# Decay differences by ScalarE Relu from broadcast rows in place of TensorE segment matmuls, with separate PSUM banks for the gate and hs fills

## The edit

The cumulative sums are stored as one fp32 row per head (`cs_dram`) in place of three bf16 pieces, and also turned by TensorE once into token order (`cs_tok`). In the loop, the rows of a tile's two heads are read from DRAM, broadcast to all partitions, and ScalarE forms `Relu(cs_tok - row)` for each chunk and head, 128x128 at a time, sixteen per tile, into `em`; one Exp per batch follows in place. The segment matmuls and Abs are gone. hs fills have banks 0 and 1, gate fills banks 2 and 3. The order on ScalarE and VectorE is changed, and the per-tile parameters are read in place and no longer copied by GpSimd.

```diff
-    pieces_dram = nc.dram_tensor("cs_pieces", [HEADS, 3, T], BF16, kind="Internal").ap()
+    cs_dram = nc.dram_tensor("cs_rows", [HEADS, T], F32, kind="Internal").ap()
...
-                    dve.tensor_copy(pieces[:, 0], csT).then_inc(pieces_done, 1)
-                    dve.wait_ge(pieces_done, 1)
-                    rest = mag.rearrange("p c h -> p (c h)")
-                    link(dve.tensor_tensor(rest, csT, pieces[:, 0], ALU.subtract))
-                    dve.tensor_copy(pieces[:, 1], rest).then_inc(pieces_done, 1)
-                    dve.wait_ge(pieces_done, 2)
-                    dve.tensor_tensor(pieces[:, 2], rest, pieces[:, 1], ALU.subtract).then_inc(pieces_done, 1)
+                    dve.tensor_copy(cs_rows, csT).then_inc(cs_kept, 1)
...
+                        if f == 2:
+                            pe.wait_ge(cs_kept, 1)
+                            pe.wait_ge(m_done, TC)
+                            for c in range(TC):
+                                last = pe.transpose(bank[:, 6 + c // NC, bass.ts(c % NC, HEADS)], cs_rows[:, bass.ts(c, CH)], ident[:])
+                            last.then_inc(cs_turned, 1)
...
+            hs_bank, gate_bank = bank[:, 0:2], bank[:, 2:4]
...
+                    def cs_for(t, b):
+
+                        if t:
+                            sp.wait_ge(s[DROPS[b]], 2 * NC * t)
+                        two_heads = cs_dram[2 * t:2 * t + 2, bass.ts(b, SEQ)]
+                        sp.dma_start(rows[:, b], two_heads.partition_broadcast(P)).then_inc(rows_loaded[b], 16)
...
                         if z == 0:
                             if b == 0:
                                 pe.wait_ge(ring["lo"], t + (G + 1))
+                            after(pe, "taps", u - 2)
+                            project(pe, hs_bank[:, b], t % 2, z, b).then_inc(s["filled"], 1)
+                        else:
                             after(pe, "gate_ready", u - 2)
-                        else:
-                            after(pe, "taps", u)
-                        project(pe, proj_bank[:, b], t % 2, z, b).then_inc(s["filled"] if z == 0 else gate_filled, 1)
+                            project(pe, gate_bank[:, b], t % 2, z, b).then_inc(gate_filled, 1)
...
-                    def segs(t, b):
-
-                        u = t * 2 + b
-                        q = t % 2
-                        if b == 0:
-                            pe.wait_ge(seg_loaded[q], (t // 2 + 1) * 32)
-                        after(pe, "exp_done", u - 1)
-                        for c in range(NC):
-                            last = pe.matmul(seg_bank[:, c], seg_s[:, q, bass.ts(NC * b + c, CH)],
-                                             seg_l[:, q, :, bass.ts(NC * b + c, CH)], start=True, stop=True)
-                        last.then_inc(s["seg_full"], 1)
...
+                    def drop(t, b):
+
+                        u = t * 2 + b
+                        act.wait_ge(rows_loaded[b], (t + 1) * 16)
+                        after(act, "y_full", u - 2)
+                        for c, h in per_chunk_head(b):
+                            act.activation(em[:, b, h, c], rows[:, b, h, bass.ts(c, CH)], ACT.Relu, scale=-1.0,
+                                           bias=cs_at(t, b, c, h)).then_inc(s[DROPS[b]], 1)
+
                     def exps(t, b):
-                        u = t * 2 + b
-                        after(act, "seg_full", u)
-                        after(act, "y_full", u - 2)
-                        act.activation(seg_bank[:], seg_bank[:], ACT.Abs).then_inc(s["abs_done"], 1)
-                        after(act, "abs_done", u)
-                        act.activation(em[:, b].rearrange("p h c l -> p c h l"), seg_bank[:], ACT.Exp, scale=-1.0).then_inc(s["exp_done"], 1)
+
+                        act.wait_ge(s[DROPS[b]], 2 * NC * (t + 1))
+                        act.activation(em[:, b], em[:, b], ACT.Exp, scale=-1.0).then_inc(s["exp_done"], 1)
...
-                    silu_gate(0, 1)
                     exp_table()
-                    exps(0, 0)
-                    for n in range(1, TILES):
+                    for n in range(1, TILES + 1):
+                        for b in range(BATCH):
+                            drop(n - 1, b)
+                        if n < TILES:
+                            tap_next(n, 0)
+                        for b in range(BATCH):
+                            exps(n - 1, b)
+                        if n < TILES:
+                            tap_next(n, 1)
+                        for b in range(BATCH):
+                            first_state(n - 1, b)
                         if n + 1 < TILES:
                             act.wait_ge(gate_filled, n * 2)
                             split_hi(act, n + 1 + G, (n + 1) % 2)
-                        for b in range(BATCH):
-                            tap_next(n, b)
-                        for b in range(BATCH):
-                            first_state(n - 1, b)
-                        exps(n - 1, 1)
-                        for b in range(BATCH):
-                            silu_hs(act, n, n % 2, b)
-                        for b in range(BATCH):
-                            silu_gate(n, b)
-                        exp_table()
-                        exps(n, 0)
-                    for b in range(BATCH):
-                        first_state(TILES - 1, b)
-                    exps(TILES - 1, 1)
+                        if n < TILES:
+                            silu_hs(act, n, n % 2, 0)
+                            silu_gate(n, 0)
+                            silu_gate(n, 1)
+                            silu_hs(act, n, n % 2, 1)
+                            exp_table()
...
                         for b in range(BATCH):
                             scale_hs(n - 1, b)
+                        if n < TILES:
+                            conv(dve, n, n, 0)
                         mix(n - 1, 0)
-                        if n < TILES:
-                            for b in range(BATCH):
-                                conv(dve, n, n, b)
                         for b in range(BATCH):
                             carry(n - 1, b)
                         mix(n - 1, 1)
+                        if n < TILES:
+                            conv(dve, n, n, 1)
```

More of the change, by code:

```diff
@@ L84, in alloc @@
             return sb, pb
-        ffn_stored, pieces_stored, grow_stored = sem("ffn_stored"), sem("pieces_stored"), sem("grow_stored")
+        ffn_stored, cs_stored, grow_stored = sem("ffn_stored"), sem("cs_stored"), sem("grow_stored")
         gated_stored = [sem(f"gated_stored{b}") for b in range(BATCH)]
@@ L129, in layer_kernel @@
             w_lo = sb("w_lo", [P, 2, 2, KT, P], F32R)
-            par_now = sb("par_now", [P, 2, 2, 8])
             warm = sb("warm", [P, 1])
@@ L133, in layer_kernel @@
             dtr = sb("dtr", [P, TC, HEADS])
-            seg_s = sb("seg_s", [P, 2, T], BF16)
-            seg_l = sb("seg_l", [P, 2, 2, T], BF16)
+            cs_tok = sb("cs_tok", [P, TC, HEADS])
             _, pb = alloc(front)
             bank = pb("bank", [P, 8, SEQ])
[L138 to L144, removed]
+            par_bc = lambda z, g: par[:, (PAR_B if z else PAR_C) + g]
+            par_of = lambda t: par[:, t]
             filled2 = sem("filled2")
@@ L176, in layer_kernel @@
                 m_sb, z_sb = [cb[:, i].rearrange("p g c l -> p g (c l)") for i in range(2)]
-                pieces = sb("pieces", [P, 3, T], BF16)
                 xt = sb("xt", [P, TC, HID])
@@ L218, in layer_kernel @@
                 cst_full, dec_full = sem("cst_full"), sem("dec_full")
-                decays, pieces_done, zx_done, grow_done = sem("decays"), sem("pieces_done"), sem("zx_done"), sem("grow_done")
+                decays, cs_kept, cs_turned, zx_done, grow_done = sem("decays"), sem("cs_kept"), sem("cs_turned"), sem("zx_done"), sem("grow_done")
                 grow = sq.rearrange("p c h -> p (c h)")
+                cs_rows = mag.rearrange("p c h -> p (c h)")
                 bb = ExitStack()
@@ L243, in _ @@
                         sp.dma_start(ffn_dram[c * CH:(c + 1) * CH], m_sb[:, c]).then_inc(ffn_stored, 16)
-                    sp.wait_ge(pieces_done, 3)
-                    sp.dma_start(pieces_dram, pieces[:]).then_inc(pieces_stored, 16)
+                    sp.wait_ge(cs_kept, 1)
+                    sp.dma_start(cs_dram, cs_rows).then_inc(cs_stored, 16)
                     sp.wait_ge(grow_done, 1)
@@ L269, in _ @@
                         split_lo(pool, w, w)
[L271 to L282, removed]
                     for c in range(TC):
@@ L333, in _ @@
                         act.activation(to_end[:, b], bank[:, b, 0:(NC - 1) * HEADS].rearrange("p (c h) -> p c h", h=HEADS), ACT.Exp).then_inc(decays, 1)
-                    act.wait_ge(pieces_done, 2)
+                    act.wait_ge(cs_kept, 1)
                     act.activation(grow, bank[:, 4:6].rearrange("p b t -> p (b t)"), ACT.Exp).then_inc(grow_done, 1)
@@ L337, in _ @@
```

(105 more changed lines are left out.)

## The program it belongs to

```python
A_cs = jnp.cumsum(A_dt, axis=-1)
Lmat = jnp.exp(segsum(A_dt))            # exp(A_cs[l] - A_cs[s]) for s <= l
Gm = jnp.einsum('bclhn,bcshn->bclsh', Cc, Bc)
M = Gm * Lmat.transpose(0, 2, 3, 4, 1)
Y_diag = jnp.einsum('bclsh,bcshp->bclhp', M, X)
...
y = (Y_diag + Y_off).reshape(b, L, H, P) + D_res
scan_out = y.reshape(b, L, INTER)
xg = scan_out * jax.nn.silu(gate)
```

## Baseline

| | |
|---|---|
| time, median of 3 | 1704.06 us (1702.73 to 1704.11) |
| profiled execution | 1702.81 us, span 1701.1 us |
| busy: PE, DVE, ACT, POOL | 1654.2, 1277.8, 1026.6, 843.2 us |
| busy between 300 and 1250 us: PE, DVE, ACT, POOL | 950.0, 674.8, 649.2, 666.4 us |
| granted TensorE clock between 300 and 1250 us | 1.00 |
| ACT, mean of one: Abs and Exp, 128x1024 | 1009 and 1029 ns |
| ACT, mean of one: Silu of hs, 128x512 | 626 ns |
| ACT, from SBUF without a per-partition operand: 128x128 and 128x1024 | 314 and 1046 ns |
| DMA, mean | 110 GB/s |

### Its profile

The page is one execution under the profiler, slowest core; times in us unless marked ns, Lnnn a source line. Parts: engine busy times, 40 slices in busy tenths (PEclk is TensorE's granted clock), DMA queues, the critical chain, the costliest instruction groups (busy, mean ns, idle before and its releaser), DMA issues. The chain is left out here.

```text
span 1701.1 us, 28755 instructions
## 1 busy us (share of the span) xinstructions
PE 1654.2 (97%) x10908; PEld 1399.3 (82%) x10908; DVE 1277.8 (75%) x2068; ACT 1026.6 (60%) x1424; POOL 843.2 (50%) x572
## 2 busy tenths in 40 slices
PE   5889999999999999999999999999998899999999
PEld 4678888888888888888888888888887688888887
DVE  5888767676767677676767777676767898888896
ACT  3454467666666767666666767666666454544442
POOL 3612267676767677676767667676766100000000
PEclk9899999999999999999999999999999899999999
DMA  3031133333333323233333323333234643333321
GB/s 133 1 115 41 38 105 121 95 115 102 105 116 101 120 95 120 95 116 105 103 118 102 120 95 116 99 111 110 101 120 149 239 170 129 121 124 147 149 99 50
DMA packets 92280, 187.63 MB, mean 110 GB/s; under 512 B 7280, under 2 KB 43248, under 8 KB 89968
## 3 DMA queue, kind: packets, MB, share of 16 engines
q1 hardware_dynamic: 92144, 185.79, 32.4%
HBM read 146.70 MB, written 39.06 MB: 109 GB/s over the span
## 5 line engine op out<-in xcount | busy, mean ns | idle before, releaser
L58 PE MATMUL bank<-x_hi,w_hi 128*128 128x512 f32 x1152 | 460.4, 400 | 3.0 <-DVE bc L535 1.4
L60 PE MATMUL bank<-x_hi,w_lo 128*128 128x512 f32 x1152 | 451.3, 392 | 0.0
L59 PE MATMUL bank<-x_lo,w_hi 128*128 128x512 f32 x1152 | 450.4, 391 | 0.0
L949 DVE TENSOR_TENSOR em<-em,cb 128x1024 f32<-128x1024 f32 x128 | 232.1, 1814 | 103.6 <-ACT em L878 103.6
L535 DVE SCALAR_TENSOR_TENSOR hs<-bank,par_tile,hs 128x511 f32<-128x511 f32 (+2 forms) x384 | 286.7, 747 | 20.1 <-ACT hs L527 2.4
L1012 POOL TENSOR_TENSOR xw<-xd,to_end 128x384 f32<-128x384 f32 x128 | 104.2, 835 | 348.0 <-DVE xd L940 348.0
L58 PEld LDWEIGHTS bank<-x_hi,w_hi 128*128 128x128 f32 x1152 | 216.7, 188 | 47.7 <-issue 3.5
L60 PEld LDWEIGHTS bank<-x_hi,w_lo 128*128 128x128 f32 x1152 | 216.1, 188 | 46.0
L59 PEld LDWEIGHTS bank<-x_lo,w_hi 128*128 128x128 f32 x1152 | 216.7, 188 | 42.4
L972 DVE SCALAR_TENSOR_TENSOR yg<-hs,par_tile,bank 128x512 f32<-128x512 f32 x128 | 95.7, 747 | 198.3 <-PE bank L845 198.3
L1021 POOL TENSOR_TENSOR cg<-grow,c_ch 128x768 f32<-128x768 f32 x128 | 234.3, 1851 | 0.0
(11 more groups left out here) (170 smaller groups left out, 2950.8 us busy)
## 6 DMA issues: line engine op xcount, KB each, us to landing
grow<-cs_grow SPq DMA_DIRECT2D x128, 384.0 KB, 4.0
w_raw<-w_pairs SPq DMA_DIRECT2D x72, 512.0 KB, 4.3
gated<-yg SPq DMA_DIRECT2D x128, 256.0 KB, 2.0
g_raw<-gated SPq DMA_DIRECT2D x15, 2048.0 KB, 8.2
cb<-w_out SPq DMA_DIRECT2D x16, 1024.0 KB, 7.2
xt<-x SPq DMA_DIRECT2D x4, 512.0 KB, 5.3
x_plus_ffn<-cb SPq DMA_DIRECT2D x8, 256.0 KB, 2.1
acc<-x_plus_ffn SPq DMA_DIRECT2D x1, 2048.0 KB, 10.7
```

The source lines that it names most:

```text
L58: pe.matmul(out, a_hi, b_hi, start=first, stop=False)
L59: pe.matmul(out, a_hi, b_lo, start=False, stop=False)
L60: return pe.matmul(out, a_lo, b_hi, start=False, stop=last)
L949: dve.tensor_tensor(em[:, b].rearrange("p h c l -> p h (c l)"), em[:, b].rearrange("p h c l -> p h (c l)"), cb[:, b, q:q + 1].rearrange("p ...
```

## On the chip

The kernel now needs 1.2% less time.

The changed kernel takes 1682.06 us (median of 4, 1681.92 to 1683.44) beside 1703.39 us of the kernel before in the same job: ratio 0.9877, 95% interval 0.986 to 0.9894, so 1.2% faster. The prediction was 1731 us and slower.

What follows compares the result with a forecast made beforehand. A ScalarE-VectorE ring was taken to bound the loop: 13.05 us plus 4.8 us of Relu, 17.9 us a tile, 0.45 more than now, 29 us over 64 tiles; forecast 1731 us, range 1672 to 1768.

Steps and rivals of the forecast that it cites:

- the ring: Loop: silu of hs, table load, sixteen Relu, tap, conv 0, mix 0, carry, mix 1, conv 1 follow one another without overlap.
- TensorE was the limit: Middle stage before the change: TensorE, busy in every slice, sets the pace at 17.42 us a tile.
- what leaves it: TensorE in the loop: two groups of four segment matmuls go, 0.88 us a tile, leaving 16.54 us if TensorE stayed limit.
- the ring's length: Loop, per tile: 13.05 us before the Relu plus 4.8 us for them, 17.9 us, 0.45 more than now.
- the sign: Whole kernel: slower at 0.66, same at 0.06, faster at 0.28; the ring adds 29 us over 64 tiles.
- sixteen Relu: ScalarE in the loop: sixteen Relu at 0.30 us each take 4.8 us a tile, in place of two Abs of 1.01 us.
- two convolutions and the carry: VectorE's part of the loop: both convs and the carry take 6.46 us a tile, read from the earlier profile.
- two mixes: VectorE's part of the loop: two mixes of 1.80 us each per tile, as in the earlier profile.
- one Relu: ScalarE in the loop: 0.30 us each, from copies 0.61 us apart at 512 columns, less 384 columns at 0.8 ns.
- The strongest other outcome: Loop: Relu of 128 columns every 0.22 us, ring under TensorE's 16.6 us, whole about 1652 us; faster had 0.28.
- the front comes out even: Stage ahead of the loop: it loses the splitting of the sums and gains transposes, about even.
- the DMA: Loop: the broadcast rows read from DRAM land well ahead of their use; no size given.

## Afterwards

### Why the prediction was wrong

**Main cause of the measured outcome.** The change takes eight bf16 matmuls of 128x256 per tile from TensorE, whose floor falls from 17.42 to 16.50 us a tile, and a ring between ScalarE and VectorE (Silu, Relu and tap on the one, convolutions, carry and mixes on the other, each waiting for the one before) then holds the pace at 17.16 us. A mix is VectorE's multiplication of the decay matrix with C·B. That is 0.26 us a tile better, 16 to 17 us over 64 tiles, out of 21.3 us measured (1703.39 to 1682.06); most of the rest was won ahead of the second stage. With GpSimd's splitting of the weights moved off the ring's second mix the same kernel took 1642.56 us, and with half as many, twice as wide Relu 1643.05 us, both at 16.50 us a tile with TensorE never idle between 300 and 1250 us. No run put the shared PSUM banks or the old order back alone; TensorE had no idle time in that stretch before the change, so there was none there for the separate banks to remove.

**Right: TensorE was the limit, and what leaves it.** The removed matmuls were priced at 0.88 us a tile from their weight loads (0.44 us for four), which gave a floor of 16.54 us. The floor measured is 16.50.

**Right: the ring.** The prediction named it before any run: Silu of hs, table load, Relu, tap, then conv 0, mix 0, carry, mix 1, conv 1, in program order. The waits of the changed kernel show it (VectorE 5.1 us a tile for the tap, ScalarE 2.9 us for the convolution), and shortening either engine's part moved the time by 39 us.

**Wrong: the ring's length, and with it the sign.**

| part of the ring, us | predicted | measured |
|---|---|---|
| Silu, table load, warming | 2.06 | 2.05 |
| sixteen Relu | 4.80 | 4.68 |
| tap and handing over | 0.93 | 0.83 |
| two convolutions and the carry | 6.46 | 6.33 |
| two mixes | 3.60 | 3.27 |
| sum | 17.85 | 17.16 |

The ring was put at 17.9 us against 17.42 of before, 0.45 us slower; it is 0.26 us faster. The largest term missed is the mixes. Both were taken at the 1.80 us that they took before, but that was not the cost of the multiplication: a mix had a wait for GpSimd in it. The splitting of the weights in the kernel before:

```profile
710.59 2.41 POOL L162 TENSOR_TENSOR w_lo<-w_raw,w_hi 128x1024 fp32r<-128x1024 f32 x1
```

In four places the length of a mix is what was left of GpSimd's running instruction plus 1.07 to 1.09 us: before the change 0.73 left and 1.80 taken (mix 1 at 712.27, splitting until 713.00); after it 1.13 and 2.22; with the scaling of C held back 1.80 and 2.88; with eight Relu of 256 columns, 1.52 and 2.60. With nothing running a mix takes 1.22 us as recorded, 1.13 to the next start. The new order put mix 0 into GpSimd's pause, by 0.09 us, and mix 1 further into the splitting: 0.33 us less together. The other 0.36 us are four small terms, all of them taken too long, that add up in one direction. Neither part alone would have turned the sign: with only the mixes right the sum is 17.52 us, with only the others right 17.49, both above 17.42. The forecast difference of 0.45 us was smaller than the error of its sum, 0.7 us, so the odds of 0.66 for slower were too firm.

That this depends on GpSimd's timing was shown by moving its work alone: with the scaling of C started beside mix 0 the kernel took 1728.6 us, slower than before the change by 1.5%. That this is close to the 1731 us of the forecast is chance: one mix took 1.21 us there and the other 2.88, neither of them 1.80.

The Trainium skill, page "SBUF — State Buffer", sections "SBUF: two separate sides" and "Who interferes with whom", says that a VectorE instruction with two SBUF inputs and a GpSimd instruction that reads SBUF exclude each other, that the first to start keeps the shared port pair for its whole length, and that the other blocks. The trace agrees in both directions: the mix reads two SBUF tiles and waits as above, and two scalings that started just behind a mix took 4.55 us in place of 3.63.

**Close: one Relu.** It was estimated at 0.30 us from a row of copies with a per-partition operand, 512 columns wide; sixteen follow one another every 0.29 us, though each is recorded at 387 ns. The strongest other outcome that the prediction named, a Relu every 0.22 us, did not happen; the gain came by another road. The Trainium skill, page "ScalarE: Activation LUTs", section "What ACT_TABLE_LOAD costs", gives 280 ns plus 0.833 ns a column with one pointer operand and an overlap of 93 ns between neighbours; the estimate by it, 387 ns and one every 294 ns, agrees with the trace, 387 ns and one every 292 ns.

**Wrong: the front comes out even.** The second stage began 5.8 us earlier in the trace after (94.31 against 100.13 us). Of this, 1.1 us was there before any of the removed work had an effect: a VectorE copy ahead of it started at 40.23 against 41.34 us. Counted from that copy, the front takes 54.1 to 54.4 us in four traces of the changed front and 58.8 in the kernel before, so 4.4 to 4.7 us less. Two effects are seen: a VectorE operation took 2.30 us beside GpSimd's memsets and 0.70 without them, and the two bf16 splits that ScalarE had waited for are gone. With the removed work put back as work without a use the kernel took 1686.96 us, 4.9 more; in its trace 2.9 to 3.2 of that lie in the front, and about 2 in the second stage, where the granted clock was 0.71 between 100 and 110 us. Which operations gave the other 1.2 to 1.8 us of the front's gain was not shown.

**Right: the DMA.** The broadcast rows raise the traffic between 300 and 1250 us from 108 to 170 GB/s, and none of the waits listed for that stretch is for them.

### What to carry to other kernels

When work leaves the engine that sets the pace, look for the ring that the new program order closes through the other engines, and sum it from start to start of records, with every duration taken at its length without contention plus the waits that the new order will bring. A VectorE multiplication of two SBUF tiles had no fixed price here while GpSimd worked (the mix took 1.22 to 2.88 us): find out from the timeline what GpSimd does at that moment, and move its work with a wait before shortening anything else; here one such wait was worth 39 us, nearly twice the change itself. When the two sides of a comparison differ by less than the error of the sum, say so in the odds.

### What was not expected of the hardware

A mix of VectorE waited for the GpSimd instruction in flight to within 0.02 us (it ended 1.07 to 1.09 us after that instruction, in four places), while the convolution and the carry, which read one operand from PSUM, kept their 0.75 and 0.23 us beside GpSimd's work. A memset of GpSimd, which reads nothing, also held up a VectorE tensor_scalar: 2.10 to 2.30 us beside it, 0.70 without.
